# Adjacency cast to bf16 by a load that GpSimd issues, masks made from 16-bit values, and a new order of the steps

**Profile.** The page is one execution under the profiler, slowest core; times in us unless marked ns, Lnnn a source line. Parts: engine busy times, 40 slices in busy tenths (PEclk is TensorE's granted clock), DMA queues, the critical chain, the costliest instruction groups (busy, mean ns, idle before and its releaser), DMA issues.

```text
span 1846.3 us, 39172 instructions
## 1 busy us (share of the span) xinstructions
PE 1768.4 (96%) x13188; PEld 1661.9 (90%) x13188; DVE 1759.5 (95%) x4800; ACT 1525.3 (83%) x3656; POOL 1028.5 (56%) x1425
## 2 busy tenths in 40 slices
PE   4899999999999999999999999999999999999984
PEld 3789999999999999999999999999999999999974
DVE  6799999999999999999999999999999999999873
ACT  4669888889888889988888988888988888988865
POOL 4335556665555665555665555665555665555545
PEclk8999999999999999999999999999999999999997
DMA  5100222102222101222210222211222211211010
GB/s 200 24 12 1 58 58 58 53 15 51 58 58 58 56 27 36 58 58 58 59 35 25 58 58 58 58 36 24 58 59 58 58 37 23 58 58 47 24 24 24
DMA packets 123141, 89.30 MB, mean 48 GB/s; under 512 B 71360, under 2 KB 106176, under 8 KB 122944
## 3 DMA queue, kind: packets, MB, share of 16 engines
q1 hardware_dynamic: 122944, 86.79, 17.6%
HBM read 53.22 MB, written 16.78 MB: 38 GB/s over the span
## 4 chain that ended last, share of the span: by engine, by line
DVE 53%; ACT 24%; PE 10%; POOL 6%; issue 6%; DMA 1%; SPq 0%; DVEq 0%; POOLq 0%; ACTq 0%
DVE prob L498 10%; ACT prob L392 7%; DVE ht_lo L508 7%; ACT prob L396 5%; DVE prob L520 5%; DVE prob L547 4%; DVE prob L552 4%; DVE stats L481 3%; DVE stats L482 3%; DVE prob L535 2%; DVE h L498 2%; POOL pl L338 2%; POOL rstd L330 2%; DVE pen L469 2%; PE ps L567 2%
## 5 line engine op out<-in xcount | busy, mean ns | idle before, releaser
L334 POOL TENSOR_TENSOR ht_lo<-h,ht_hi 128x256 fp32r<-128x256 f32 x384 | 321.5, 841 | 603.6 <-ACT ht_hi L376 577.6
L569 PE MATMUL ps<-ht_hi,pl 128*128 128x256 f32 x1536 | 433.7, 282 | 0.0
L520 DVE CUSTOM_DVE_ANT_0 prob<-prob,pen 128x512 f32<-128x512 f32 x384 | 301.5, 802 | 8.3 <-ACT prob L392 8.2
L569 PEld LDWEIGHTS ps<-ht_hi,pl 128*128 128x128 f32 x1536 | 292.3, 190 | 0.0
L396 ACT ACTIVATE prob<-prob,neg_max 128x512 f32<-128x512 f32 x384 | 284.5, 744 | 1.3 <-DVE neg_max L520 1.1
L392 ACT ACTIVATE prob<-ps,h 128x512 f32<-128x512 f32 x384 | 272.2, 709 | 1.2 <-PE ps L628 1.2
L567 PE MATMUL ps<-wg_hi,ht_hi 128*128 128x258 f32 x768 | 232.5, 303 | 8.8 <-DVE ht_lo L508 6.8
L369 ACT ACTIVATE ht_hi<-ps 128x512 fp32r<-128x512 f32 x320 | 191.6, 608 | 35.3 <-PE ps L603 33.5
L330 POOL TENSOR_TENSOR rstd<-var_eps,half_t 128x2 f32<-128x2 f32 x256 | 207.0, 809 | 20.0
L569 PE MATMUL ps<-wg_hi,ht_lo 128*128 128x258 f32 x768 | 218.2, 284 | 0.0
L498 DVE TENSOR_SCALAR prob<-xs,mean_var,rstd 128x256 f32<-128x256 f32 x384 | 213.8, 596 | 3.9 <-POOL rstd L330 3.5
(11 more groups left out here) (90 smaller groups left out, 5627.3 us busy)
## 6 DMA issues: line engine op xcount, KB each, us to landing
prob<-adj SPq DMA_DIRECT2D x32, 1024.0 KB, 5.3
xs<-x SPq DMA_DIRECT2D x32, 512.0 KB, 4.1
out<-xs SPq DMA_DIRECT2D x32, 512.0 KB, 4.3
pen<-pen SPq DMA_TRANSPOSE x128, 3.3
tprob<-L_gnn_a SPq DMA_DIRECT2D x2, 256.0 KB, 8.0
prob<-L_gnn_w_root SPq DMA_DIRECT2D x2, 256.0 KB, 7.7
prob<-L_gnn_w_rel SPq DMA_DIRECT2D x2, 256.0 KB, 7.0
tprob<-L_gnn_W SPq DMA_DIRECT2D x1, 256.0 KB, 3.9
```

The costliest lines, as they stand in the source:

```text
L334: pool.tensor_tensor(ht_lo[s][:, t, :], h[s][:, t, 0:D], ht_hi[s][:, t, 0:D].bitcast(F32), ALU.subtract).then_inc(whl_ready[s], 1)
L520: dve.tensor_tensor_reduce(prob[s][:, t, :], prob[s][:, t, :], penalties[s][:, t, :], -1.0, -LOWEST, ALU.add, ALU.min, neg_max[s][:, t:t + ...
L569: mm = pe.matmul(acc, ll, rh, start=False, stop=(j == len(pairs) - 1))
```

**Old kernel.**

| what | before |
| --- | --- |
| time, median of 3 runs | 1849.59 us (1848.77 to 1849.64) |
| time of the profiled execution | 1848.1 us |
| span of the profiled execution | 1846.3 us |
| granted TensorE clock, mean | 0.989 |
| busy: TensorE matmul | 1768.4 us (96%) |
| busy: VectorE | 1759.5 us (95%) |
| busy: ScalarE | 1525.3 us (83%) |
| busy: GpSimd | 1028.5 us (56%) |
| issue to landing, load of adj (1024 KB, SyncE's queue), median | 5.3 us |

**Reference program.**

```python
def gat(h, adj, W, a):                       # layer 0
    Wh = h @ W
    e = leaky_relu(src[:, :, None] + dst[:, None, :], 0.2)
    att = softmax(where(adj > 0, e, NEG_BIG), axis=2)
    return relu(att @ Wh)
# layer 1: the mask is adj == 0, W is transposed, no relu
# layer 3: as layer 0, but the softmax runs over axis=1, and elu at the end
# layer 2: twice, with mask = (adj == 1)
    out = h @ w_root + b + (mask^T @ h) / deg @ w_rel;   h = elu(out)
for each layer:  x = x + layer(relu(layernorm(x)), adj)
```

**Patch.** adj is loaded by a DMA that GpSimd issues and that casts int32 to bf16 on the way into the first half of the slot's `prob` buffer. The wait for the slot's last product stands in GpSimd's in-order list with it (la in `POOL_PLAN`, right ahead of the next problem's rs). The three mask passes read bf16 in place of int32. The transposing DMAs are counted on the semaphore of the stored output. The plans of all engines are replaced by others; their shift is 61.826 in place of 61.837, and only the lines of GpSimd and SyncE that bear on the load are shown.

```diff
-STARTS = [0.000, 61.837, 123.674, ...
+STARTS = [0.000, 61.826, 123.652, ...
...
 POOL_PLAN = """
-    39.244:rs:0:0 43.357:rs:0:1 71.215:wl:0:0 71.502:wl:0:1 72.137:wl:0:2 72.211:wl:0:3 85.091:ad:0:0
...
+    46.083:la:0:0 47.484:rs:0:0 48.111:rs:0:1 71.710:wl:0:0 71.711:wl:0:1 71.941:wl:0:2 76.098:wl:0:3
...
 SP_PLAN = """
-    0.000:lx:0:0 46.337:la:0:0 190.473:td:3:0 299.203:ou:3:0
+    0.000:lx:0:0 238.115:td:3:0 308.639:ou:3:0
 """
...
-I32 = mybir.dt.int32
...
-        def adj_raw(s):
-            return prob[s][:].bitcast(I32)
+        def adj_cast(s):
+            return prob[s][:, 0:2, :].bitcast(BF16).rearrange("p q (t j) -> p (q t) j", j=N)
...
-        x_in, out_stored = sems("x_in out_stored")
-        adj_in, = sems("adj_in")
+        x_in, adj_in = sems("x_in adj_in")
+        out_stored, = sems("out_stored")
...
         @block.sync
         def _(sp):
-            def load_adj(s, n):
-                sp.dma_start(adj_raw(s), adj[SLOTS * n + s].rearrange("(t p) j -> p t j", p=P))\
-                    .then_inc(adj_in[s], DMA)
-
...
-            load_adj(0, 0)
...
-            load_adj(1, 0)
...
-            load_adj(2, 0)
             load_x(3, 0)
-            sp.wait_ge(w3_ready, 2)
-            sp.wait_ge(wc_ready, 4)
-            load_adj(3, 0)
             for s, n, what, i, t in steps_of(SP_PLAN):
-                if what == "la" and n:
-                    sp.wait_ge(att_ps[s], 12 * n)
-                    load_adj(s, n)
-                elif what == "lx" and n:
+                if what == "lx" and n:
...
-                        sp.wait_ge(out_stored[last_use % SLOTS], DMA * (last_use // SLOTS + 1))
+                        sp.wait_ge(out_stored[last_use % SLOTS], DMA * 5 * (last_use // SLOTS + 1))
                     load_x(s, n)
...
                         sp.dma_start_transpose(pen1[s][:, :, q * P:(q + 1) * P], pen0[s][:, q, :])\
-                            .then_inc(adj_in[s], DMA)
+                            .then_inc(out_stored[s], DMA)
...
+            def load_adj(s, n):
+                pool.dma_start(adj_cast(s), adj[SLOTS * n + s].rearrange("(t p) j -> p t j", p=P))\
+                    .then_inc(adj_in[s], DMA)
+
+            for s in range(SLOTS - 1):
+                load_adj(s, 0)
             for s, n, what, i, t in steps_of(POOL_PLAN, POOL_PREPARE):
-                if what == "lo3":
+                if what == "la" and n:
+                    pool.wait_ge(att_ps[s], 12 * n)
+                    load_adj(s, n)
+                elif what == "lo3":
                     pool.wait_ge(hi_done, 3)
                     pool.tensor_tensor(wg_lo[2][:, :, 0:D], w3_raw, wg_hi[2][:, :, 0:D].bitcast(F32), ALU.subtract)\
                         .then_inc(w3_ready, 1)
...
                     pool.tensor_tensor(wc_lo[i // 2][:, :, (i % 2) * D:(i % 2 + 1) * D], wc_raw[i],
                                        wc_hi[i // 2][:, :, (i % 2) * D:(i % 2 + 1) * D].bitcast(F32), ALU.subtract)\
                         .then_inc(wc_ready, 1)
+                    if i == 3:
+
+                        pool.wait_ge(w3_ready, 2)
+                        pool.wait_ge(wc_ready, 4)
+                        load_adj(3, 0)
                 elif what == "rs":
                     two = slice(2 * t, 2 * t + 2)
                     pool.wait_ge(mv_ready[s], 8 * n + 2 * i + t + 1)
...
                     dve.wait_ge(w3_in, 2 * DMA)
                     turned_vectors(2, w3_raw, 10).then_inc(w3_ready, 1)
                 elif what == "mk" and i == 0:
-                    dve.wait_ge(adj_in[s], DMA * (5 * n + 1))
-                    dve.tensor_scalar(pen0[s][:], adj_raw(s), 0.0, MASKED, ALU.is_le, ALU.mult)\
+                    dve.wait_ge(adj_in[s], DMA * (n + 1))
+                    dve.tensor_scalar(pen0[s][:], adj_cast(s), 0.0, MASKED, ALU.is_le, ALU.mult)\
                         .then_inc(masks_ready[s], 1)
                 elif what == "mk" and i == 1:
-                    dve.tensor_scalar(pen1[s][:], adj_raw(s), 0.0, MASKED, ALU.is_equal, ALU.mult)\
+                    dve.tensor_scalar(pen1[s][:], adj_cast(s), 0.0, MASKED, ALU.is_equal, ALU.mult)\
                         .then_inc(masks_ready[s], 1)
                 elif what == "mk" and i == 2:
-                    dve.tensor_scalar(edge[s][:], adj_raw(s), 1.0, None, ALU.is_equal).then_inc(masks_ready[s], 1)
+                    dve.tensor_scalar(edge[s][:], adj_cast(s), 1.0, None, ALU.is_equal).then_inc(masks_ready[s], 1)
                 elif what == "st":
                     if i == 0:
                         dve.wait_ge(x_in[s], DMA * (n + 1))
...
                         elif i == 1:
                             dve.wait_ge(masks_ready[s], 3 * n + 2)
                         else:
-                            dve.wait_ge(adj_in[s], DMA * (5 * n + 5))
+                            dve.wait_ge(out_stored[s], DMA * (5 * n + 4))
                     dve.wait_ge(leaky_ready[s], 12 * n + 4 * g + t + 1)
                     dve.tensor_tensor_reduce(prob[s][:, t, :], prob[s][:, t, :], penalties[s][:, t, :],
                                              -1.0, -LOWEST, ALU.add, ALU.min, neg_max[s][:, t:t + 1])\
```

More of the change, by code:

```diff
@@ L20 @@
 GAT_OF_LAYER = {0: 0, 1: 1, 3: 2}
[L25 to L30, removed]
@@ L31 @@
-DVE_PREPARE = [(43.98, 'g0', 0), (47.04, 'g1', 0), (68.95, 'g3', 0)]
-POOL_PREPARE = [(69.33, 'lo3', 0), (73.45, 'cl', 0), (73.47, 'cl', 1), (73.49, 'cl', 2), (73.51, 'cl', 3)]
-PE_PLAN = """
[L34 to L42, removed]
+STARTS = [0.000, 61.826, 123.652, 185.478, 247.304, 309.130, 370.956, 432.782, 494.608, 556.434, 618.260,
+          680.086, 741.912, 803.738, 865.564, 927.390, 989.216, 1051.042, 1112.868, 1174.694, 1236.520,
+          1298.346, 1360.172, 1421.998, 1483.824, 1545.650, 1607.476, 1669.302, 1731.128, 1792.954,
+          1854.780, 1916.606]
@@ new lines @@
+PE_PREPARE = [(52.83, 'w1t', 0)]
+ACT_PREPARE = [(48.79, 'hi0', 0), (54.76, 'hi1', 0), (70.23, 'hi3', 0), (74.77, 'ch', 0), (74.79, 'ch', 1), (74.81, 'ch', 2), (74.83, 'ch', 3)]
+DVE_PREPARE = [(50.36, 'g0', 0), (55.12, 'g1', 0), (70.97, 'g3', 0)]
+POOL_PREPARE = [(74.76, 'lo3', 0), (77.47, 'cl', 0), (77.49, 'cl', 1), (77.51, 'cl', 2), (77.53, 'cl', 3)]
+PE_PLAN = """
+    50.632:tn:0:0 52.457:tn:0:1 53.894:vl:0:0 55.815:vl:0:1 58.357:vl:0:2 60.977:vl:0:3 68.963:ot:0:0
+    76.549:tr:0:0 78.613:tr:0:1 79.069:pd:0:0 83.264:tr:0:2 84.671:pd:0:1 88.251:tr:0:3 88.465:pd:0:2
+    91.375:pd:0:3 100.768:tn:1:0 102.804:vl:1:0 103.103:tn:1:1 108.016:vl:1:1 109.066:vl:1:2 110.841:vl:1:3
+    113.032:ot:1:0 119.581:tr:1:0 130.530:tr:1:1 131.689:pd:1:0 132.678:tr:1:2 133.183:pd:1:1 134.189:tr:1:3
+    139.159:pd:1:2 141.213:pd:1:3 147.410:tn:2:0 152.885:tn:2:1 153.021:wc:0:0 161.117:wc:0:1 162.533:wc:0:2
+    163.578:wc:0:3 164.894:ag:0:0 166.848:ag:0:1 168.628:ag:0:2 172.251:ag:0:3 173.118:tn:3:0 176.986:wc:1:0
+    183.781:tn:3:1 195.595:wc:1:1 197.452:wc:1:2 201.651:wc:1:3 206.506:ag:1:0 208.707:ag:1:1 214.250:ag:1:2
+    224.281:ag:1:3 231.826:tn:4:0 233.346:tn:4:1 237.538:vl:3:0 238.456:vl:3:1 239.920:vl:3:2 252.633:vl:3:3
+    255.728:ot:3:0 288.278:pd:3:0 289.995:pd:3:1 291.338:pd:3:2 292.469:pd:3:3
@@ L43 @@
 """
 ACT_PLAN = """
[L45 to L59, removed]
+    51.478:hi:0:0 52.803:hi:0:1 55.907:cp:0:0 60.758:cp:0:1 61.378:cp:0:2 63.491:cp:0:3 70.457:wh:0:0
@@ new lines @@
+    70.458:wh:0:1 71.251:pr:0:0 71.366:wh:0:2 74.367:pr:0:1 74.826:ex:0:0 75.124:pr:0:2 76.098:wh:0:3
+    76.549:tp:0:0 78.031:ex:0:1 78.487:pr:0:3 80.736:tp:0:1 80.984:ex:0:2 82.416:ro:0:0 83.559:tp:0:2
+    84.501:ex:0:3 84.978:ro:0:1 88.251:tp:0:3 91.334:ro:0:2 97.402:ro:0:3 102.761:hi:1:0 104.095:hi:1:1
+    105.356:cp:1:0 107.973:cp:1:1 108.613:wh:1:0 108.614:wh:1:1 109.066:cp:1:2 112.371:wh:1:2 113.031:cp:1:3
+    114.150:wh:1:3 114.254:pr:1:0 114.719:pr:1:1 114.981:ex:1:0 115.291:pr:1:2 121.545:ex:1:1 122.617:tp:1:0
@@ new lines @@
+    125.038:pr:1:3 126.417:ex:1:2 130.465:tp:1:1 133.931:tp:1:2 134.188:ex:1:3 140.445:tp:1:3 148.318:hi:2:0
+    155.050:hi:2:1 159.002:yh:0:0 161.169:yh:0:1 163.749:yh:0:2 164.636:yh:0:3 168.210:cn:0:0 168.313:ce:0:0
+    174.958:hi:3:0 176.278:cn:0:1 177.700:ce:0:1 186.341:yh:1:0 193.642:hi:3:1 199.619:yh:1:1 201.604:yh:1:2
+    204.249:yh:1:3 220.987:cn:1:0 223.566:ce:1:0 226.834:cn:1:1 226.835:ce:1:1 231.871:hi:4:0 233.346:hi:4:1
+    238.114:cp:3:0 241.908:cp:3:1 254.098:cp:3:2 255.728:cp:3:3 257.808:pr:3:0 261.503:pr:3:1 262.824:ex:3:0
@@ L60 @@
+    264.932:pr:3:2 265.316:hp:3:0 267.907:ex:3:1 268.466:pr:3:3 269.744:hp:3:1 271.389:sc:3:0 272.231:ex:3:2
+    272.468:wh:3:0 274.652:hp:3:2 280.724:sc:3:1 281.710:ex:3:3 282.812:wh:3:1 282.813:sc:3:2 282.814:wh:3:2
+    283.592:hp:3:3 285.711:sc:3:3 285.712:wh:3:3 289.653:on:3:0 289.708:ox:3:0 290.475:on:3:1 290.476:ox:3:1
+    291.338:on:3:2 291.902:ox:3:2 293.053:on:3:3 294.005:ox:3:3
 """
 DVE_PLAN = """
-    23.047:st:0:0 27.830:av:0:0 28.377:st:0:1 33.078:av:0:1 42.811:nm:0:0 44.583:nm:0:1 45.120:lo:0:0
```

(27 more changed lines are left out.)

**Outcome.** Run time stayed within half a per cent, up by 0.4%.

The changed kernel takes 1856.78 us, median of 6 runs (1856.01 to 1857.17), against 1849.59 us of the kernel before (1848.77 to 1849.67, 6 runs). The ratio is 1.004 with a 95% interval of 1.0027 to 1.0053: it is slower by 7.2 us, 0.4%. The span of the profiled execution is 1854.7 us, against 1846.3.

The account below looks back on a forecast made before the run. The prediction took nearly full VectorE, with TensorE right behind, as the bound, at about 55.1 us per problem. Of 47 us saved on masks it counted 22: 1849.6 - 22 = about 1828 us, range 1802 to 1856.

Parts of the forecast that it names:

- TensorE and VectorE are both nearly full in the middle: Middle of the run: TensorE 198.68 and VectorE 198.42 us busy of 200; the chain runs mainly through VectorE.
- The masks save 1.46 us of VectorE's time per problem, the edge pass nothing: VectorE's mask passes: both bf16-to-bf16 passes fall to half, the float32-output edge pass keeps its time; 47 us over 32 problems.
- About half of the 47 us, 22 us, can be had: Whole run: TensorE's idle time gives 12 us in all, refill after waits some more; 22 us taken as gain.
- There is room for the load on GpSimd, only its place can hurt: GpSimd's list: 110.80 of 200 us busy, so the cast load fits; its place ahead of rstd (1.03 us) can hurt.
- The strongest way to slower: a late rstd: GpSimd waits, rstd comes 2 x 1.03 us late, VectorE idles: net 0.6 us per problem, about 1869 us; slower: chance 0.21.

**Why the prediction was wrong.**

The main cause of the measured 7.2 us is the new order of the steps. With the load by GpSimd and the 16-bit masks in the old order, the load planned at 43.3 us, ahead of the second root of the variance of layer 0, the kernel took 1847.22 us against 1847.88 of the kernel before (ratio 0.9994, 0.9985 to 1.0004). With the same load and masks in the new order it took 1856.78 against 1849.59 (1.004, 1.0027 to 1.0053). The distance between the pen0 passes of successive problems was 55.01 us in the first and 55.39 in the second, 55.05 before. The new order hurts the old load and masks as well: 1876.74 us against 1848.29. The load is not the cause: in the new order, with the 16-bit passes but the load int32 and issued by SyncE (so that the masks are not those of the problem), the time was 1863.33 us, 6.6 more than with GpSimd's load. This price of the order holds for the best place of the load that was tried in the old one; at another place there, the old order was the slower one (below).

Point by point:

- **TensorE and VectorE are both nearly full in the middle.** Right. When the masks alone were made shorter, TensorE went from 10% to 61% of the chain that ended last.
- **The masks save 1.46 us of VectorE's time per problem, the edge pass nothing.** Right, measured 1.54 us: both penalty passes went to 684 ns, the edge pass from 1211 to 1218. The Trainium skill, "VectorE: DVE Perf Modes", section "The perf-mode tier table", gives 693 ns for such a pass of 2048 bf16 elements in SBUF and 1227 ns in fp32. The trace agrees on the first, 684 ns; the int32 pass, 1216 ns where undisturbed, lies near the second.
- **About half of the 47 us, 22 us, can be had.** This is the step that failed first. With the old load and order kept and only the mask passes made 16-bit (their contents then without meaning), the kernel gained 5.0 us (1844.53 against 1849.49). I took TensorE's idle time and the part of its busy time that is refill after waits as slack that a quicker VectorE gives back. It gave back 0.04 us per problem. TensorE's recorded waits, all ahead of transpositions fed by a normalisation, even grew from 6.2 to 9.9 us between 300 and 1600 us. My reading, argued and not tested: TensorE's waits come at fixed places of the order, behind the work of the other engines at that moment, and the masks do not stand in front of them.
- **The new order was given no term at all.** This is the second step that failed. With the same load and masks, the old order was level with the kernel before (0.7 us faster, within the interval) and the new one 7.2 us slower, so the order costs 7 to 8 us, more than the 5.0 us that the masks brought. In the changed kernel VectorE idles 9 us in 200 while TensorE starts 0.7% fewer matmuls (10420 for 10492 in 1400 us).
- **There is room for the load on GpSimd, only its place can hurt.** Right, but for a way that the prediction did not name. With load and masks of the change in the old order, the load at its old planned time of 46.3 us, the kernel took 1871.90 us; one step earlier 1847.22; at 57.0 us, 1890.31. In the first, two normalisations of VectorE beside GpSimd's issue of the load and the three instructions pushed behind it took 3.10 us in place of 1.20, and TensorE started nothing for 1.30 us; in the last, the masks waited 1.8 us for their data.
- **The strongest way to slower: a late rstd.** It did not come. VectorE's idle time behind rstd at the normalisations into `prob` fell from 3.5 to 1.6 us (at those into `h` it rose from 0.2 to 1.2), though GpSimd stood about 1 us per problem at the wait for the last product. The outcome was slower for another reason.

What in the new order sets 55.39 us is settled only in part. TensorE has the same 412 matmuls per problem in either order; what differs is how long it is held up between them. Over 22 problems in the middle of the traces, I counted each step from the start of one matmul to the start of the next that was over 0.1 us longer than the median step for that number of columns. In the old order with the same load and masks there are three to four such steps per problem, 1.14 us too long in all; in the changed kernel there are six to seven, 1.43 us. By this estimate they are 0.29 of the 0.38 us between the two, and the rest lies in smaller losses. In the kernel before they come to 1.11 us, and with the masks alone made shorter to 1.14: the shorter masks gave none of them back. Beside GpSimd's long subtraction (L338, into `pl`, 1.34 us) three normalisations per problem take 0.99 to 1.38 us in the changed kernel, one in the old order.

Which of these sets the pace stays open. One gap of TensorE was traced: a normalisation of 1.38 us, held by that subtraction, ahead of a transposition that started 0.66 us after the matmul before it, where 0.23 is usual. With two steps of GpSimd exchanged that gap went, another of 1.04 us came, the distance stayed at 55.39 us and the time was 1859.59 us. No single gap is shown to be the price; that they belong to one loop through several engines is a reading and not tested.

**What to carry to other kernels.**

Where two engines are both above 99% busy, price a saving on one of them by what the other leaves free, and measure that with the saving alone (here 5 of 49 us). Treat a regenerated order as a change with its own term, and test it against the old order with the new work. A step inserted in GpSimd's list moves all that follows it: look which operations of VectorE those steps then meet, and try the neighbouring places, as one place was worth 24.7 us here.

**What the runs showed of the hardware.**

- A normalisation of VectorE (128x256, float32 in and out), 0.40 us alone, that starts while a subtraction of GpSimd runs lasts until that has ended: 1.38 us beside one of 1.34, and 0.15 us past its end. In the trace of the kernel before, each of some 240 normalisations that began well inside a subtraction or an addition of GpSimd ended after it, by 0.15 us in the median. The int32 pass, 1216 ns alone, took 1685 where a subtraction of 0.74 us had begun 0.14 us ahead of it. The Trainium skill, "SBUF — State Buffer", section "Who interferes with whom", says that a VectorE operation in a mode that uses two ports shares one pair of them with GpSimd, and that whichever issues first gets it for its whole instruction while the other stands still. The traces agree.
- The one that waits is not always next. In the old order with the load at 46.3 us the second normalisation lasted through an addition and two subtractions of GpSimd that followed one another without a pause, 2.22 us in all, to 0.16 us past the end of the last.
- Beside the issue of a load by GpSimd (0.82 us) both outcomes occur: with the load at 46.3 us the normalisation that began 0.03 us after it took 0.97 us; with the load at 43.3 us one that began 0.12 us after it took 0.40 us, in 27 problems. What decides between them is open. A root of the variance on GpSimd (128x2 elements, 0.70 to 0.88 us) held none: 0.41 us beside it.
- The load by GpSimd of 1 MB cast to half its size landed in 5.5 us (median), the int32 load of SyncE in 5.3.
